# A fused FFN, attention, FFN layer on eight cores: order of the first loads, of the bias row, and of the start of the last FFN

**Profile.** One profiled execution on the slowest core, in us unless ns is written; L12 is line 12 of the kernel. 1 busy time (PEld: TensorE's weight loads), 2 busy tenths in 40 slices (PEclk: granted clock), 3 DMA queues, 4 the chain that ended last, 5 costly groups with the idle time before them and its releaser, 6 DMA issues.

```text
span 3350.5 us, 39735 instructions; the slowest of 8 cores (3325.5 to 3350.5 us)
## 1 busy us (share of the span) xinstructions
PE 2832.6 (85%) x12992; PEld 1172.3 (35%) x12992; DVE 1215.1 (36%) x2036; ACT 1227.7 (37%) x1873; POOL 372.9 (11%) x500
## 2 busy tenths in 40 slices
PE   0009699999999968888998788987689999999998
PEld 0004244444444423332332332322234444444443
DVE  0000543454345435444333635442223322332233
ACT  0004224422442203455676244667542234223421
POOL 2000000000000003222112222222200000000000
PEclk9999899999999979999999999998899999999999
DMA  9992222322221064352422544232271111111010
GB/s 176 145 251 38 75 67 69 92 76 66 70 79 63 35 179 114 112 148 77 123 64 92 162 129 135 65 135 68 73 244 52 54 42 45 51 59 43 26 51 32
DMA packets 181620, 307.88 MB, mean 92 GB/s; under 512 B 113134, under 2 KB 113168, under 8 KB 170672
## 3 DMA queue, kind: packets, MB, share of 16 engines
q1 hardware_dynamic: 148512, 178.29, 18.6%
q0 software_dynamic: 32912, 127.05, 14.0%
HBM read 220.88 MB, written 92.54 MB: 94 GB/s over the span
## 4 chain that ended last, share of the span: by engine, by line
PE 73%; DVE 8%; DMA 7%; another core or an unknown queue 5%; issue 3%; ACT 2%; SPq 1%; POOL 1%; DVEq 0%; ACTq 0%; POOLq 0%
PE pw L298 26%; PE pw L319 25%; PE pw L586 7%; PE pw L495 5%; PE pw L564 4%; PE pw L504 3%; PE pw L514 2%; ACT ae L645 2%; DMA f1lnt<-f1xn 1%; DMA aden<-au 1%; DVE f1cnt L404 1%; DMA den<-arcp 1%; DVE ax L697 1%; DMA arb<-den 1%
## 5 line engine op out<-in xcount | busy, mean ns | idle before, releaser
L645 ACT ACTIVATE ae<-pw,anegc 128x1024 bf16<-128x1024 f32 (+3 forms) x640 | 614.8, 988 | 378.8 <-PE pw L564 374.5
L319 PE MATMUL pw<-f1lnt,f1wfc 128*128 128x512 bf16 x2048 | 448.9, 382 | 280.1 <-DMA f1lnt<-f1xn 246.5
L319 PE MATMUL pw<-f3lnt,f3wfc 128*128 128x512 bf16 x2048 | 443.5, 379 | 2.4 <-ACT f3h L365 2.4
L298 PE MATMUL pw<-f3wpr,f3h 128*128 128x512 bf16 x2048 | 443.3, 379 | 0.0
L298 PE MATMUL pw<-f1wpr,f1h 128*128 128x512 bf16 x2048 | 443.3, 379 | 0.0
L586 PE MATMUL pw<-ae,av 128*65 128x512 bf16 (+3 forms) x1280 | 363.3, 374 | 53.7 <-DVE ae L764 53.1
L319 PEld LDWEIGHTS pw<-f1lnt,f1wfc 128*128 128x128 bf16 x2048 | 200.8, 98 | 526.6 <-issue 289.5
L365 ACT ACTIVATE f3h<-pw 128x512 bf16<-128x512 f32 x256 | 152.8, 597 | 539.6 <-PE pw L319 539.6
L282 ACT ACTIVATE s_rs<-s_mv,c_eps 128x1 f32<-128x1 f32 x96 | 28.0, 291 | 846.1 <-DVE s_mv L277 846.0
L564 PE MATMUL pw<-aq,ak 64*128 64x512 bf16 (+3 forms) x1280 | 239.7, 371 | 64.5 <-ACT ae L645 51.8
L495 PE MATMUL pw<-alnt,awqk 128*128 128x512 bf16 x1024 | 273.1, 392 | 23.3 <-DVE ak L684 10.7
(11 more groups left out here) (84 smaller groups left out, 1800.4 us busy)
## 6 DMA issues: line engine op xcount, KB each, us to landing
awb<-wob SPq DMA_DIRECT2D x18, 1024.0 KB, 7.6
f1xa<-x SPq DMA_DIRECT2D x32, 512.0 KB, 4.6
f1xr<-x POOLq DMA_DIRECT2D x32, 512.0 KB, 3.7
x<-f1xr POOLq DMA_DIRECT2D x32, 512.0 KB, 3.0
awqk<-wqb SPq DMA_DIRECT2D x64, 256.0 KB, 2.7
awqk<-wkb SPq DMA_DIRECT2D x64, 256.0 KB, 2.6
awb<-wvb SPq DMA_DIRECT2D x16, 1024.0 KB, 6.8
arb<-den POOLq DMA_DIRECT2D x64, 256.0 KB, 3.7
```

The source lines that it names most:

```text
L298: x = pe.matmul(PB[bank], h[:, fk * TOK + j * 128:fk * TOK + (j + 1) * 128], wpr[fk // 4][:, (fk % 4) * 1024 + hf * 512:(fk % 4) * 1024 + ...
L319: x = pe.matmul(PB[fk % 4], wfc[fk // 4][:, dk * 512 + (fk % 4) * 128:dk * 512 + (fk % 4 + 1) * 128], lnt[:, dk * TOK:(dk + 1) * TOK], sta ...
L645: a.activation(c3(ae[n % 4], 2)[:, :, u0:512], c3(PW[n % 2], 2)[:, :, u0:512], AF.Exp, bias=a_negc[w % 2][:, p:p + 1], scale=0.125).then_i ...
```

**Timings so far.**

- time, median of 3 runs (lowest to highest): 3518.82 us (3358.76 to 3538.75)
- time of the profiled execution: 3352.05 us
- its span on the slowest core: 3350.5 us
- spans of the 8 cores: 3325.5 to 3350.5 us
- granted TensorE clock, 8 cores: 0.959 to 0.964
- PE (TensorE matmul) busy: 2832.6 us, 85%
- DVE (VectorE) busy: 1215.1 us, 36%
- ACT (ScalarE) busy: 1227.7 us, 37%
- POOL (GpSimd) busy: 372.9 us, 11%
- PE busy, 0 to 246.5 us: 0
- PE busy, 420 to 1200 us (FFN1): 744.74 us
- PE busy, 1290 to 2330 us (attention): 896.52 us
- PE busy, 2480 to 3351 us (FFN3): 856.40 us
- DMA share, 0 to 246.5 us: 1.01 of 16 engines, 194 GB/s

**Computes.**

```python
x = x + 0.5 * ffn(layernorm(x), W_fc, W_proj)
x = x + attention(layernorm(x), W_q, b_q, W_k, b_k, W_v, b_v, W_o, b_o)   # causal softmax
x = x + 0.5 * ffn(layernorm(x), W_fc, W_proj)

def ffn(x, W_fc, W_proj):
    h = square(relu(x @ W_fc.T))
    y = h @ W_proj.T
    # 5 steps: mem = 0.9*mem + y - (mem > 1); spike = mem > 1
    return mean(spikes)
```

**Change tried.** In short: (1) SyncE loads x blocks 0 to 4 first, three of them into the residual buffers xr, and GpSimd issues the first weight piece only after block 3 has landed; each further piece waits for the piece two before it. (2) The casts of the attention weights and the write-backs of the FFN weights are issued between the x stores of tiles 1 to 5. (3) Matmul and VectorE no longer wait for the constants at the start. (4) The bias row becomes two groups ("c") of the attention's first window, and the loads for the attention's start are issued ahead of the last store of the normalised blocks. (5) TensorE computes 16 of the 32 column groups of FFN3's first tile ahead of the last tile's output projection; the FFN3 weight buffers are laid out and loaded for that, and the layer-norm scale of the last blocks moves on ScalarE behind those 16.

```diff
@@ gpsimd
+            g.wait_ge(xa_in[1], 16)
             g.dma_start(out=f1["wfc"][0][:], in_=d_wfc[0]).then_inc(f["wf_in"][0], 16)
             for t, d in ((c_mask, d_mask), (c_ident, d_ident), (c_ind, d_ind), (c_bqk, d_bqk), (c_bv, d_bv)):
                 g.dma_start(out=t[:], in_=d[:]).then_inc(const_in, 16)
+
             for j in range(1, 8):
+                if j >= 2:
+                    g.wait_ge(f["wf_in"][j - 2], 16)
                 g.dma_start(out=f1["wfc"][j][:], in_=d_wfc[j]).then_inc(f["wf_in"][j], 16)
             for j in range(8):
+                g.wait_ge(f["wf_in"][6 + j] if j < 2 else f["wp_in"][j - 2], 16)
                 g.dma_start(out=f1["wpr"][j][:], in_=d_wpr[j]).then_inc(f["wp_in"][j], 16)
@@ ffn1_sp
-        for n in range(2):
-            sp.dma_start(out=f1["xa"][n][:], in_=d_x[n]).then_inc(xa_in[n], 16)
+
+        for n in range(3):
+            sp.dma_start(out=f1["xr"][n][:], in_=d_x[n]).then_inc(x0_in[n], 16)
+        for n in (3, 4):
+            sp.dma_start(out=f1["xa"][n % 2][:], in_=d_x[n]).then_inc(xa_in[n % 2], 16)
...
-                if n + 2 < NBLK:
+                if 3 <= n < NBLK - 2:
                     sp.dma_start(out=f1["xa"][n % 2][:], in_=d_x[n + 2]).then_inc(xa_in[n % 2], 16)
             if i:
                 xn1_store(i - 1)
+        att_first_loads(sp)
         xn1_store(NT - 1)
@@ ffn_pool
-        for n in range(3):
-            g.dma_start(out=t["xr"][n][:], in_=src[n]).then_inc(f["xr_in"][n], 16)
-        if first:
-            for s_, d_ in ((d_wo, d_wob), (d_wq, d_wqb), (d_wk, d_wkb), (d_wv, d_wvb)):
-                g.dma_start(out=d_[:], in_=s_[:]).then_inc(wcast_out, 16)
-            for j in range(8):
-                g.wait_ge(f["wf_in"][j], 16)
-                g.dma_start(out=d_wfcb[j], in_=t["wfc"][j][:]).then_inc(w_back, 16)
-            for j in range(8):
-                g.wait_ge(f["wp_in"][j], 16)
-                g.dma_start(out=d_wprb[j], in_=t["wpr"][j][:]).then_inc(w_back, 16)
+        if not first:
+            for n in range(3):
+                g.dma_start(out=t["xr"][n][:], in_=src[n]).then_inc(f["xr_in"][n], 16)
+        casts = ((d_wq, d_wqb), (d_wk, d_wkb), (d_wv, d_wvb), (d_wo, d_wob))
         for n in range(NBLK):
+
+            if first and 4 <= n < 8:
+                g.dma_start(out=casts[n - 4][1][:], in_=casts[n - 4][0][:]).then_inc(wcast_out, 16)
+            if first and 8 <= n < 16:
+                g.dma_start(out=d_wfcb[n - 8], in_=t["wfc"][n - 8][:]).then_inc(w_back, 16)
+            if first and 16 <= n < 24:
+                g.dma_start(out=d_wprb[n - 16], in_=t["wpr"][n - 16][:]).then_inc(w_back, 16)
@@ new function, called by ffn1_sp; its parts stood at the head of att_sp
+    def att_first_loads(sp):
+
+        sp.wait_ge(FS[0]["h_psum"], 32 * NT)
+        sp.wait_ge(w_back, 256)
+        sp.wait_ge(wcast_out, 64)
+        for t in range(2):
+            for i in range(2):
+                sp.wait_ge(xn1_out[i], 32 * (t + 1))
+            lnt_load(sp, t, d_xn1, alnt[t], AS[f"lnt_in{t}"])
+            for s in range(2 * t, 2 * t + 2):
+                wqk_load(sp, s)
+        for s in range(3):
+            wbig_load(sp, s)
@@ window_groups, attention
+        if w == 0:
+            g += [("c", 0, 0, 8), ("c", 0, 1, 8)]
@@ att_pe
-        pe.wait_ge(AS["bvrep"], 1)
-        for hf in range(2):
-            pe.wait_ge(wb_in[hf], 16)
...
-            for p in range(8):
-                x = pe.matmul(PB[4 + hf], asq[p // 4][:, (p % 4) * 128:(p % 4 + 1) * 128], awb[hf][:, p * 512:(p + 1) * 512],
-                              start=p == 0, stop=p == 7)
-            x.then_inc(AS["beff_mm"], 1)
-        pe.wait_ge(AS["e01_in"], 16)
         for _ in fill_pe(pe, -1):
             pass
...
         attend(NT - 1, steps_of(NT - 1) - 1)
-        for _ in fill_pe(pe, NT):
-            pass
@@ ffn_pe
+        for i in range(NT):
+            if not first and i == 0:
+                h_mm(0, 0, 16)
+                for _ in fill_pe(pe, NT):
+                    pass
+                h_mm(0, 16, 32)
+            else:
+                h_mm(i, 0, 32)
```

More of the change, by code:

```diff
@@ L112, in bank_of @@
     return 6 + (i - G0[0]) % 2, (i - 2 if i - 2 >= G0[0] else -1)
-WBIG = [("wo", 0, -1), ("wo", 1, -1)]
-for _w in range(-1, NT + 1):
+WBIG = []
+WBIG_AT = {}
+for _w in range(-1, NT):
     if _w >= 1:
-        WBIG += [("wo", _h, GNO[_w, "o", 3, 1]) for _h in range(2)]
+        WBIG_AT[_w, "o"] = len(WBIG)
+        WBIG += [("wo", _h, GNO[_w, "o", 3, 1] if _w < NT - 1 else len(GROUPS)) for _h in range(2)]
     if _w + 1 < NT:
+        WBIG_AT[_w, "v"] = len(WBIG)
         WBIG += [("wv", _h, GNO[_w, "v", 3, _h]) for _h in range(2)]
[L125 to L136, removed]
+    if _w == 0:
+        WBIG_AT[_w, "c"] = len(WBIG)
+        WBIG += [("wo", _h, GNO[_w, "c", 0, _h]) for _h in range(2)]
+WBIG_AT[NT, "o"] = WBIG_AT[NT - 1, "o"]
+NBIG = len(WBIG)
 def build_nc():
@@ L157, in build_nc @@
     d_ind = din("ind", [128, 32], BF16)
-    d_e01 = din("e01", [2, 256])
     d_out = nc.dram_tensor("out", [NBLK, 128, D], F32, kind="ExternalOutput")
@@ L222, in build_nc @@
         a_m24 = sb(ph, "am24", [2, 4], F32)
-        a_e01 = sb(ph, "ae01", [2, 256], F32)
     with ExitStack() as ph:
-        f3w = {j: sb(ph, f"f3wfc{j}", [128, 4096], BF16) for j in (0, 1, 2, 4, 5, 6, 3, 7)}
+        f3w = {j: sb(ph, f"f3wfc{j}", [128, 4096], BF16)
+               for j in (0, 1, 2, *(5 + (i - NBIG) % 3 for i in range(3)), 3, 4)}
         f3p = {j: sb(ph, f"f3wpr{j}", [128, 4096], BF16) for j in (0, 1, 2)}
@@ L247, in build_nc @@
     LS = [{n: sem(f"ln{k}{n}") for n in ("var", "ln", "rstd", "out")} for k in range(3)]
+    x0_in = [sem(f"x0_in{i}") for i in range(3)]
     xa_in = [sem(f"xa_in{i}") for i in range(2)]
@@ L252, in build_nc @@
     AS = {n: sem("a_" + n) for n in (
-        "lnt_in0", "lnt_in1", "v_ones", "e01_in", "bo_in", "bvrep", "beff_mm", "beff", "f_psum", "f_out", "sq",
+        "lnt_in0", "lnt_in1", "v_ones", "bo_in", "bvrep", "f_psum", "f_out", "sq",
         "prod", "prod_ln", "prod_sqrt", "negc", "s_psum", "e_done", "e_mask", "av_done", "u_out", "den_in", "rcp",
@@ L302, in y_mm, with h_mm @@
                 x.then_inc(f["y_psum"], 1)
-        for i in range(NT):
+        def h_mm(i, lo, hi):
             lnt = t["lnt"][i % 2]
-            if first:
+            if lo == 0 and first:
                 pe.wait_ge(f["lnt_in"][0], 32 * (i + 1))
                 pe.wait_ge(f["lnt_in"][1], 32 * (i + 1))
-            else:
+            elif lo == 0:
                 pe.wait_ge(f["lnt_in"][i % 2], 16 * (i // 2 + 1))
-            for fk in range(32):
+            for fk in range(lo, hi):
                 if i == 0 and fk % 4 == 0:
@@ L369, in ffn_act @@
                     ln_rstd(a, 0, 4 * (i + 1) + (fk - 8) // 5)
+                if not first and i == 0 and fk == 15:
+                    for j in range(4):
+                        ln_rstd(a, 2, 4 * (NT - 1) + j)
             square(32 * i + 31)
@@ L378, in apply0 @@
                 v.wait_ge(f["lnt_in"][n % 2], 16 * (n // 2))
-            ln_apply(v, 0, n, t["xa"][n % 2], t["xn0"][n % 2])
+            ln_apply(v, 0, n, t["xr"][n] if n < 3 else t["xa"][n % 2], t["xn0"][n % 2])
         def norm0(i):
@@ L383, in norm0 @@
                 n = 4 * i + j
-                v.wait_ge(xa_in[n % 2], 16 * (n // 2 + 1))
-                ln_stats(v, st, 0, n, t["xa"][n % 2])
+                if n < 3:
+                    v.wait_ge(x0_in[n], 16)
+                else:
+                    v.wait_ge(xa_in[n % 2], 16 * ((n - 1) // 2 if n % 2 else n // 2 - 1))
+                ln_stats(v, st, 0, n, t["xr"][n] if n < 3 else t["xa"][n % 2])
                 if j:
@@ L410, in spikes @@
             if g % 2 == 0:
-                v.wait_ge(f["xr_in"][n % 3], 16 * (n // 3 + 1))
+                if first and n < 3:
+                    v.wait_ge(x0_in[n], 16)
+                else:
+                    v.wait_ge(f["xr_in"][n % 3], 16 * (n // 3 + (0 if first else 1)))
             v.scalar_tensor_tensor(xr, cnt[:], 0.1, xr, OP.mult, OP.add).then_inc(f["x_new"], 1)
@@ L428, in ffn_dve, with lnt_load, wqk_load, wbig_load @@
                 apply1(4 * i + 3)
+    def lnt_load(sp, t, src, dst, s):
+        sp.dma_start_transpose(out=c3(dst, 8), in_=src[t * TOK:(t + 1) * TOK, :]).then_inc(s, 16)
+    def wqk_load(sp, s):
+        src = d_wqb if s % 2 == 0 else d_wkb
+        sp.dma_start(out=awqk[s % 4][:], in_=src[(s % 16) // 2]).then_inc(wqk_in[s % 4], 16)
+    def wbig_load(sp, s):
+        name, hf, _ = WBIG[s]
+        sp.dma_start(out=awb[s % 3][:], in_=(d_wob if name == "wo" else d_wvb)[hf]).then_inc(wb_in[s % 3], 16)
+    def att_first_loads(sp):
[10 more added lines that the diff above has]
+            wbig_load(sp, s)
     def ffn1_sp(sp):
         f = FS[0]
-        for n in range(2):
-            sp.dma_start(out=f1["xa"][n][:], in_=d_x[n]).then_inc(xa_in[n], 16)
+        for n in range(3):
```

(89 more changed lines are left out.)

**Outcome.** The edit saved 4.3% of the run time.

The change made the kernel faster: 0.957 of the time before (95% interval 0.9503 to 0.9637), from 3347.91 and 3358.76 us to 3208.35 and 3209.97. The median of its six runs, 3479.64 us, holds runs in which the cores of one die had a lower granted clock; they are left out of this and all comparisons.

A forecast was written before the change was run, and what follows sets the result against it. The prediction took the kernel as bound by TensorE, except where it has nothing to compute on. Its terms, 155 + 20 + 25 + 20 - 5 = 215 us off the profiled 3352, gave about 3135 us, range 3060 to 3240.

The forecast's parts named there:

- First matmul at 90 us, 155 us earlier: Start of FFN1: TensorE's first matmul moves from 246.52 us to 90 us, taking some 155 us off (120 to 195).
- The first tile then costs its 56.89 and 55.42 us as before: First tile of FFN1: after the earlier start it keeps its profiled 56.89 and 55.42 us.
- strongest way to the other side: FFN1: transposes and second-tile x blocks starve until weights are in, then casts and write-backs stall later tiles 25 us each; about 3410 us.
- The 25.06 us bubble of tile 1 goes, 20 us: Second tile of FFN1: the 25.06 us bubble, read as late x blocks stalling ScalarE, goes too, counted as 20 us.
- 25 us at the attention's start: Attention's start: the 29.92 us output-weight wait and bias matmuls leave the path; q and k refill still waits behind stores; 25 us.
- 20 us at FFN3's start: End, at FFN3: 16 column groups fill the 18.91 us wait, about 20 us off with what follows.
- 5 us lost to casts in the later tiles: Later tiles of FFN1: the casts moved there may cost 5 us back.

**Why the prediction was right and wrong.**

The main cause of the outcome is the start. TensorE's first matmul moved from 246.5 to 86.6 us, because the x blocks and transposes of tile 0 no longer wait behind the whole backlog of weights, casts and write-backs; by tile 0's end 100.1 us of the 143.7 us gained were there. To take the change apart, kernels were run with plain copies in place of the transposes (same bytes, transposition left out). With the whole change such a kernel took 3190 to 3192 us; the old start put back alone gave 3316 to 3318 us, and only the casts and write-backs put back behind the weights 3274 to 3281 us. Moving those off the start is the larger part; holding the weights to two pieces made no measurable difference there (3192 and 3206 us without it).

Term by term, with a forecast of 215 us against 143.7 in the two profiles:

- **First matmul at 90 us, 155 us earlier: right in the number, in part by luck.** It came at 86.6 us, on the other cores at 65 to 93. But 90 was taken from between 50 us (the transposes are not delayed) and 130 us (they starve until the weights are in), and with copies for transposes six cores of eight began at 117 to 121 us, when the weights were in. The weights, put at 120 to 130 us, came later than that: the last piece was only issued at 164.33 us.
- **"The first tile then costs its 56.89 and 55.42 us as before": wrong, and the step that failed.** The first took 116.6 us. ScalarE has the layer-norm scales of tile 1's x blocks between tile 0's relus. The loads of the last two of these blocks were issued only at 109.30 and 153.84 us, behind transposes that wait for such scales and for VectorE, and took some 40 us each beside the weights; ScalarE waited for them, and TensorE stood still for 23.67 and 30.81 us. That the order makes the wait was shown with copies and with the weights held until tile 0's operand was in: there stood two waits of the same form (29.09 and 18.84 us), and when ScalarE's scales alone were moved behind tile 0, both vanished and the time fell from 3158 to 3160 us to 3112 to 3132 us. In the kernel with transposes the move was not run. The prediction moved a block of work forward at its old length, but that length had been measured after most transfers were over: the DMA share was 0.32 in that stretch, and 0.93 in the changed kernel. Its strongest way to the other side did name late x blocks of the second tile, but gave them a price only together with stalls in the later tiles, and none in the sum.
- **The 25.06 us bubble of tile 1 goes, 20 us: wrong.** It is 24.05 us after. It was read as late x blocks stalling ScalarE, but ScalarE's timeline after says otherwise:

```profile
269.36 0.29 ACT L280 ACTIVATE s_rs<-s_mv,c_eps 128x1 f32<-128x1 f32 x1 [11.04 <-DVE s_mv L275]
...
293.00 0.29 ACT L280 ACTIVATE s_rs<-s_mv,c_eps 128x1 f32<-128x1 f32 x1 [11.41 <-DVE s_mv L275]
```

  These are scales of tile 0's own result. By the program's order all its eight outputs finish within the last quarter of the second matmul (an estimate of 14 us, from its 55.42); VectorE then takes over 11 us for each further block of spikes and statistics, and ScalarE takes the scale of the last block before it turns to tile 1's relus. The change leaves that order alone. The wait that the prediction went by names ScalarE as what released TensorE; ScalarE's own wait, one step further back, was for VectorE in the kernel before too (three times 11.05 us, the last until 392.74 us).
- **25 us at the attention's start, where the 29.92 us wait and the bias matmuls leave the path: right in kind, somewhat small.** 37.0 us went there. The refill of the q and k weights behind SyncE's last stores, as forecast, still holds TensorE, for 4.90 us. Inside the attention 6.0 us came back, so 31 us are left. That is not matmul time (TensorE is busy for 983.27 us there, 984.70 before) but waiting, in which a new wait for VectorE's addition of the bias row stands (1.4 to 8.8 us on the eight cores), and which the prediction left out. TensorE's waits of this kind in the slowest core (us in total, times, longest):

```profile
PE pw L606 <- DVE abeff L740: 6.5, 1, 6.5
```

- **20 us at FFN3's start, where half of the first tile's column groups fill the 18.91 us wait: 11.3 us.** Its second matmul begins 22 us earlier after the attention, but FFN3's second weight matrix is not in by then: 4.98 us of waits, and 5.7 us more busy time at a granted clock of 0.90 for 1.00.
- **5 us lost to casts in the later tiles: none;** the rest of FFN1 took 810.1 us for 811.4.

The two terms of the start that failed, some 60 us in the first tile and 20 in the second, are more than the whole miss of 71 us. The times after, 3208 and 3210 us, do lie in the stated range of 3060 to 3240 us, but by its width: the start brought 100.1 us, less than the 120 that the prediction gave as its least.

**What to carry to other kernels.**

When an engine is given its first operand earlier, do not move the work behind it at its old length: look what each engine's program has interleaved into that stretch for the next stage, and when the transfers for that land under the new traffic. Work that serves the next tile, placed in an in-order engine between steps that another engine waits for, turns a late load for the next tile into a stall of the present one. Bulk traffic that nobody needs yet belongs out of the start: here, with copies for transposes, it cost some 86 us, against some 32 us for holding the weights back until the first operand was in.

**What the runs showed of the hardware.**

- A 256 KB copy or transpose of 2.7 us (median) took 37 to 54 us beside bulk loads, a single transpose in the kernel before 77.1 us; a copy took nearly the same beside two queued weight pieces (52.6 us) as beside sixteen (54.1 us).
- Transposes and plain copies of the same piece size share the DMA engines differently. Beside transposes the last of 16 weight pieces was issued at 164.33 us, beside copies at 107.80 us; in return a transpose came through in 36.8 us, a copy in 52.6. The packets of the queue that carried the transposes and x blocks took 64.1% of the DMA engines' time for 3.40 MB in 65 us, with copies 13.1% for 4.19 MB in 125 us. Why is open.
- Slow landings also delay issues. The four transposes of tile 0 were issued over 53.15 us beside the weights, since with two source buffers the fourth waits until the second has landed; four copies with the weights held back were issued within 6.48 us. The x load behind them on the queue was issued at 62.69 us in the first case and at 16.40 us in the second.
